# Graph attention with layer norm: a tile's low-part value matmuls in two runs of eight

## The edit

`values` is parted in two. The high-part matmuls of a quarter stay where they were and wait for `p_hi` rather than `p_lo`. The low-part ones of two quarters follow each other behind the second and the fourth bank, with the wait for `p_lo` in front of the first. The last tile of each head but the last head keeps four low-part runs of four. The sequence of additions into a y bank changes with it; the number of matmuls doesn't.

```diff
+LO_EVERY = 2
-                def values(tau, g):
+                def values_hi(tau, g):
                     h, t = divmod(tau, TILES)
                     y = y_bank[tau % 2]
                     if g == 0:
-                        pe.wait_ge(p_lo, 4 * (tau + 1))
+                        pe.wait_ge(p_hi, 4 * (tau + 1))
                         if tau >= 2:
                             pe.wait_ge(y_added, tau - 1)
...
-                    chunks = range(TPB * g, TPB * (g + 1))
-                    for j in chunks:
+                    for j in range(TPB * g, TPB * (g + 1)):
                         nc.tensor.matmul(y[:], p_split[tau % 2][:, HI, j * P:(j + 1) * P],
                                          v_split[:, j].rearrange("p s d -> p (s d)"), start=(j == 0), stop=False)
-                    for j in chunks:
+
+                def values_lo(tau, first, last):
+                    y = y_bank[tau % 2]
+                    if first == 0:
+                        pe.wait_ge(p_lo, 4 * (tau + 1))
+                    for j in range(TPB * first, TPB * (last + 1)):
                         mm = nc.tensor.matmul(y[:, 0:D], p_split[tau % 2][:, LO, j * P:(j + 1) * P],
                                               v_split[:, j, HI], start=False, stop=(j == CHUNKS - 1))
-                    if g == BANKS - 1:
+                    if last == BANKS - 1:
                         mm.then_inc(y_done, 1)
+
+                def values(tau, g):
+                    values_hi(tau, g)
+                    if tau % TILES == TILES - 1 and tau < ALL - 1:
+                        values_lo(tau, g, g)
+                    elif g % LO_EVERY == LO_EVERY - 1:
+                        values_lo(tau, g + 1 - LO_EVERY, g)
```

## What the kernel has to compute

```python
q = (x @ Wq).reshape(8, 2048, 256)        # k and v alike
a = einsum('hnd,hmd->hnm', q, k) / 16 + adj + adj
a = where(adj == 0, -1e6, a); a = softmax(a); a = where(adj == 0, 0, a)
o = einsum('hnm,hmd->hnd', a, v).transpose(1, 0, 2).reshape(2048, 2048)
out = layernorm(x + o @ Wout)
```

## Where the time went without the edit

| what | value |
|---|---|
| time, median of 3 | 1827.27 us (1826.62 to 1828.08) |
| span of the profiled execution | 1826.6 us |
| TensorE matmuls busy | 1798.8 us, 98% |
| TensorE weight loads busy | 1582.2 us, 87% |
| VectorE, ScalarE, GpSimd busy | 1122.2, 852.8, 984.9 us |
| low-part value matmuls (line 420) | 2048, 325.8 us |
| high-part value matmuls (line 417) | 2048, 549.1 us; idle before them 8.6 us |

### One profiled run, no edit

The page is one execution under the profiler, slowest core; times in us unless marked ns, Lnnn a source line. Parts: engine busy times, 40 slices in busy tenths (PEclk is TensorE's granted clock), DMA queues, the critical chain, the costliest instruction groups (busy, mean ns, idle before and its releaser), DMA issues.

```text
span 1826.6 us, 29365 instructions
## 1 busy us (share of the span) xinstructions
PE 1798.8 (98%) x10272; PEld 1582.2 (87%) x10272; DVE 1122.2 (61%) x2318; ACT 852.8 (47%) x1411; POOL 984.9 (54%) x762
## 2 busy tenths in 40 slices
PE   8998989999999999999999999999999999999998
PEld 7887789888898889988899888988889888898887
DVE  6888855665555565555555666555555566546667
ACT  5654554444454445444454444544444444544433
POOL 7878864544644555444554555644455454554443
PEclk9999999999999999999999999999999999999999
DMA  7788875666656666466664666657665566655664
GB/s 250 249 251 267 257 211 154 192 191 195 178 157 185 191 195 186 142 198 194 189 188 142 199 188 190 183 153 201 190 180 173 162 198 196 187 159 169 171 178 140
DMA packets 186995, 345.97 MB, mean 189 GB/s; under 512 B 39392, under 2 KB 96736, under 8 KB 170464
## 3 DMA queue, kind: packets, MB, share of 16 engines
q10 hardware_dynamic: 92032, 200.59, 35.5%
q1 hardware_dynamic: 94816, 143.50, 28.5%
HBM read 190.84 MB, written 18.87 MB: 115 GB/s over the span
## 4 chain that ended last, share of the span: by engine, by line
PE 85%; DVE 1%; SPq 0%; issue 0%; ACT 0%; ACTq 0%; DMA 0%; DVEq 0%
PE bank L400 34%; PE y_bank L417 22%; PE bank L365 17%; PE y_bank L420 12%; SPq L304 0%; DVE y_acc L742 0%; DVE blocks L654 0%; ACTq L567 0%; PE bank L385 0%; DVE p_split L748 0%; DVE y_acc L677 0%; DMA p_turned<-blocks 0%; DVE y_acc L674 0%; ACT m_sb L558 0%; DVE ln L714 0%
## 5 line engine op out<-in xcount | busy, mean ns | idle before, releaser
L471 POOL TENSOR_TENSOR p_split<-p_turned,p_split 128x512 fp32r<-128x512 f32 x510 | 649.7, 1303 | 579.2 <-ACT p_split L539 578.9
L400 PE MATMUL bank<-k_split,q_split 128*128 128x512 f32 x3072 | 794.7, 394 | 0.0
L400 PEld LDWEIGHTS bank<-k_split,q_split 128*128 128x128 f32 x3072 | 546.2, 190 | 90.2
L417 PE MATMUL y_bank<-v_split,p_split 128*128 128x512 f32 x2048 | 549.1, 390 | 8.6 <-POOL p_split L471 8.1
L631 DVE CUSTOM_DVE_ANT_0 t_p<-bank,m_sb 128x512 f32<-128x512 f32 x512 | 350.8, 687 | 231.7 <-PE bank L400 204.5
L417 PEld LDWEIGHTS y_bank<-v_split,p_split 128*128 128x128 f32 x2048 | 382.6, 188 | 92.4 <-POOL p_split L471 11.0
L530 ACT ACTIVATE t_p<-t_p,small 128x2048 f32<-128x2048 f32 x128 | 257.0, 2008 | 392.7 <-DVE small L643 392.7
L460 POOL TENSOR_TENSOR w_slot<-raw_w,w_slot 128x512 fp32r<-128x512 f32 x192 | 250.5, 1305 | 220.7 <-ACT w_slot L510 217.4
L654 DVE STREAM_TRANSPOSE blocks<-t_p 128x2048 f32<-128x2048 f32 x128 | 295.9, 2311 | 97.6 <-ACT t_p L530 77.9
L420 PEld LDWEIGHTS y_bank<-v_split,p_split 128*128 128x128 f32 x2048 | 313.5, 189 | 40.2
L539 ACT ACTIVATE p_split<-p_turned 128x512 fp32r<-128x512 f32 x512 | 287.7, 620 | 86.9 <-DMA p_turned<-blocks 82.8
(11 more groups left out here) (44 smaller groups left out, 644.4 us busy)
## 6 DMA issues: line engine op xcount, KB each, us to landing
m_sb<-m_dram ACTq DMA_DIRECT2D x112, 1024.0 KB, 5.2
p_turned<-blocks SPq DMA_DIRECT2D x1532, 64.0 KB, 2.2
p_turned<-blocks ACTq DMA_DIRECT2D x516, 64.0 KB, 2.8
blocks<-in_adj_dram SPq DMA_DIRECT2D x64, 256.0 KB, 4.2
raw_w<-in_L_gnn_Wv_dram ACTq DMA_DIRECT2D x64, 256.0 KB, 3.4
m_dram<-m_sb SPq DMA_DIRECT2D x16, 1024.0 KB, 6.4
raw_w<-in_L_gnn_Wq_dram ACTq DMA_DIRECT2D x63, 256.0 KB, 3.3
raw_w<-in_L_gnn_Wk_dram ACTq DMA_DIRECT2D x61, 256.0 KB, 4.0
```

What stands on the lines that cost most here:

```text
L400: mm = nc.tensor.matmul(dst[:], q[:, a, k, f * P:(f + 1) * P], k_split[:, kk, k, b * BANK:(b + 1) * BANK], start=(i == 0), stop=(i == len( ...
L417: nc.tensor.matmul(y[:], p_split[tau % 2][:, HI, j * P:(j + 1) * P], v_split[:, j].rearrange("p s d -> p (s d)"), start=(j == 0), stop=False)
L471: nc.gpsimd.tensor_tensor(lo, p_turned[:, i * BANK:(i + 1) * BANK].rearrange("p (j b) -> p j b", b=QUAD), hi.bitcast(F32), ALU.subtract).t ...
```

## Expected

TensorE was taken to bound the kernel from about 240 to 1800 us. Removed width steps save 3.4 us, part may come back, waits and end count nothing: 1827.3 - 2.3 = 1825.0 us, range 1821.5 to 1827.8.

## On the chip

The edit hardly moved the run time (-0.13%).

| what | before | after |
|---|---|---|
| time, median of 21 runs each | 1827.04 us (1824.4 to 1829.27) | 1824.52 us (1823.17 to 1827.51) |
| ratio to before, 95% interval | | 0.9987 (0.9981 to 0.9993) |
| span of the profiled execution | 1826.6 us | 1823.8 us |
| TensorE matmuls busy | 1798.8 us | 1794.9 us |

The change made the kernel 2.5 us faster, 0.13%. The execution profiled after took 1825.55 us by the clock that the medians come from, 1.75 us more than its span, so spans are compared with spans. In the views PE is TensorE, DVE VectorE, ACT ScalarE and POOL GpSimd; a wait put down to `issue` is one for which the profile names no releaser.

The account below looks back on a forecast made before the run.

Parts of the forecast that it names:

- TensorE without idle time from 240 to 1800 us: Main stretch of the kernel: TensorE bounds it with no idle time, so the change is worth its effect on matmul spacing.
- A step to wider matmuls costs 0.02 us: Behind banks one and three without a projection: 168 steps from 256-wide to 512-wide matmuls go, saving 3.4 us.
- Part may come back, 1.1 us: Low-part matmuls: four-runs may be spaced closer than eight-runs, so of the 3.4 us only 2.3 us was counted.
- The sum, 2.3 us: Whole kernel: the net saving counted, taking 1827.3 us to 1825.0 us.
- The waits for the low splits hardly pay: TensorE, 100 to 240 us: 7.8 us of waits for GpSimd; time saved only lengthens the 4.6 us stop at 229.7.
- Nothing from the end: From 1804 us: two waits (0.24 and 0.53 us) go, but ScalarE's and VectorE's work sets the last chain; nothing counted.
- The strongest way to slower: Each tile's eight-run and additional wait: 4.5 us cost minus 3.4 saved, 1828.4 us; slower by over 0.2% had chance 0.07.

## Looking back

### Why the prediction was right

The prediction said 1825.0 us, 2.3 less than before, and no certain gain beyond 0.2%. Measured are 1824.5 us, 2.5 less. The main cause of the gain is that the steady part, where TensorE starts one matmul after another without a gap, holds fewer steps from 256-wide to 512-wide matmuls: six score matmuls take 1.360 us behind wide ones and 1.387 behind narrow ones, and a head takes 223.11 us rather than 223.59.

- *TensorE without idle time from 240 to 1800 us, so that only the spacing of matmuls counts.* Right. The busy time of matmuls is 780 of 780 us from 320 to 1100 us before and after, while 0.48 us a head was saved inside it. The Trainium skill ("Perfetto Trace Analysis", Identifying the Most-Contended Engine) calls matmul busy time a poor measure of how near TensorE is to its limit; the trace agrees.
- *A step to wider matmuls costs 0.02 us, at 24 places in each of seven heads: 3.4 us.* The mechanism was right, the size too small, and this is the term that was mis-sized. Six scores take 1.387 to 1.388 us behind 256-wide matmuls and 1.360 behind 512-wide ones, so a step costs 0.027 to 0.028 us and 168 of them 4.6. The prediction took the difference to a stretch of 24 scores, 5.47 us or 1.368 for each six, which starts behind 256-wide matmuls itself and so holds a step of its own: 24 x 0.2267 are only 5.44. The Trainium skill ("TensorE: Matmul & The Clock Gate", Back-to-back issue gap) has N / 2.4 + 2.5 ns for the spacing of isolated matmuls of N columns at the full clock, 215.8 ns for 512 and 109.2 for 256 by an estimate from it, and about 131 ns for 512 in a sustained stream with weight loads. By a spacing that depends on N alone the change would have saved nothing. The trace agrees with neither: at a granted clock of 1.00 it has 227 and 120 ns, and a cost that depends on the neighbour; the measurement decides.
- *Part may come back, 1.1 us, from the longer spacing of a run of eight.* Right, and close. A run of eight low parts takes 0.953 us and two of four 2 x 0.472, 0.008 less, since the first two matmuls of a 256-wide run behind wide ones are spaced 0.113 and 0.119 us rather than 0.120, and a joined run has this once. 168 times that is 1.3 us.
- *The sum, 2.3 us.* 4.6 - 1.3 = 3.3, and the lengths of the heads give 7 x 0.48 = 3.4: the steady part gained a good 1 us more than forecast. That the total came so near is in part luck. The profiled execution reached the second head 0.44 us later than the one before, for which the prediction had nothing, and the medians differ by 2.5 us where the spans differ by 2.8.
- *The waits for the low splits hardly pay, since TensorE then stands still longer near 230 us.* Right. With the new wait alone and the low parts in runs of four the kernel took 1826.5 us, ratio to before 0.9999 (0.9990 to 1.0008); with the runs of eight and the wait of before, 1823.85 us, ratio 0.9981 (0.9972 to 0.9990). After the change TensorE waits 13.0 us between 100 and 240 us, before 12.4, under other names. VectorE never waits for scores there, before or after, which fits that it sets the pace; no run changed its work, so this part is argued.
- *Nothing from the end.* Right. From the start of the last 24 score matmuls in a row to the end it is 1826.6 - 1779.68 = 46.9 us before and 1823.8 - 1776.80 = 47.0 after, though two waits of TensorE, 0.24 and 0.53 us, are gone.
- *The strongest way to slower, an eight-run and a second wait that cost 0.02 us more than the steps save.* It did not come: the run of eight costs 0.008, and with the additional wait of each tile alone a head takes 223.59 us, as before.

Open is whether the new wait costs something in the first head. The first group of 48 projection matmuls, which marks the second head, starts at 279.45, 277.70 and 277.75 us in the three kernels with the wait of before and at 279.89, 279.53 and 278.54 in the three with the new one, one execution each; the difference of the means, 1.0 us, is less than the 1.75 us by which the first three differ. Why the step of width costs what it does was not tried either.

### What to carry to other kernels

When an engine shows no idle time, measure from start to start and sort by what stands ahead: the order of wide and narrow matmuls may move the time where the busy share cannot. A wait that is taken away ahead of a later stop of the same engine moves to that stop. And a run of matmuls is also time for another engine: moving low parts on, from behind the second bank to behind the fourth, saved 0.14 us a head in spacing and cost 0.56 us in five of seven heads, where VectorE was not yet ready, so that the kernel took 1827.2 us.

### What was not expected of the hardware

- The cost of stepping from 256-wide to 512-wide matmuls is spread over the first five wide ones (0.233, 0.236, 0.228, 0.232 and 0.231 us from start to start rather than 0.227) and does not depend on the length of the narrow run ahead: six scores take 1.387 to 1.388 us behind one, four or eight narrow matmuls. A single wide one between narrow ones pays 0.010 us, four pay 0.023, six 0.027. So with high and low parts one by one, 12 more steps a tile, a head takes only 1.28 us more (224.87 against 223.59).
- After the change, behind the stop of 5.07 us near 230 us, twelve 256-wide matmuls start over 2.70 us (234.80 to 237.50) rather than 1.44: the granted clock is 0.50 there, the lower of its two levels, 1.2 rather than 2.4 GHz. From 180 to 240 us it averages 0.94 of full.
- One of VectorE's operations on a single column, 0.22 us by itself, took up to 1.39 us while GpSimd worked. With all sixteen low parts behind the fourth bank 89 of its 128 instances took over 0.4 us, and each ended 0.01 to 0.02 us after an operation of GpSimd.
